# First attention of a fused network on one core: tiles 3 to 7 get split queries and keys turned by DMA transposes, tiles 0 to 2 by TensorE

## What was changed

Tiles 0 to 2 keep the transposes of TensorE. For tiles 3 to 7 the sync engine issues one DMA transpose of the split queries into QT and one of the split keys into K2; the stages q and k (TensorE transpose, then copy) are gone for them. For the DMA transpose the key tile KS grows to four places of 64 columns per key head, with the keys written by GpSimd to places 0 and 3 and zeros elsewhere, set once by a new stage z. K2 has its two middle axes exchanged, so that the second operand of the scores is read in two runs of 64 columns. YS, YG and ACC of the last layer now lie in KS. The scheduler gets the new stages, other costs and other urgencies (the table of urgencies, all of whose values differ, is left out), so the order of all engines' stages is written anew.

```diff
+BY_PE = 3
...
+    "const": dict(z="pool 1.8", i="pool 2.2", m="pool 4.9", g="pool 4.9"),
+    "attn0": dict(c="pool 2.3", v="dve .83 pool .56", ln="dve 2.47", q="pe .45 act 1.02", k="pe .45 dve 1.41", tq="sp 2.2", tk="sp 2.2",
...
+    "attn1": dict(kv="pe 1.07 act 1.2 dve .42 pool 1.54", k="sp 2.2", v="dve .83 pool .55", ln="dve .41",
+                  x="pe .23 act .37", w="pe .87 dve 2.34", q="sp 2.2", s="pe .6 dve .69",
...
-LOADED = {("attn1", "k"): 21.0, ("attn0", "c"): 4.6, ("attn0", "b"): 12.0, ("ffn0", "u"): 23.0, ("attn1", "kv"): 9.0, ("ffn1", "z"): 33.0,
+LOADED = {("attn1", "k"): 28.0, ("attn0", "tq"): 28.0, ("attn0", "tk"): 28.0, ("attn0", "c"): 4.6, ("attn0", "b"): 12.0, ("ffn0", "u"): 23.0, ("attn1", "kv"): 9.0, ("ffn1", "z"): 33.0,
...
-LAND = {("attn1", "k"): 3.2, ("attn1", "q"): 3.2}
+LAND = {("attn0", "tq"): 2.4, ("attn0", "tk"): 2.6, ("attn1", "k"): 2.3, ("attn1", "q"): 2.3}
...
-SWITCH = 4397.5
-CHANGE = 98.8
-SLACK = {"act": 0.2, "dve": 0.356, "pe": 0.001, "pool": 2.535, "sp": 0.192}
+SWITCH = 12396.8
+CHANGE = 244.4
+SLACK = {"act": 0.2, "dve": 0.151, "pe": 0.064, "pool": 0.216, "sp": 0.391}
...
-        for i in range(2):
-            add(a("q", i), a("ln"))
-        add(a("k"), a("c"))
+        by_pe = t < BY_PE
+        if by_pe:
+            for i in range(2):
+                add(a("q", i), a("ln"))
+            add(a("k"), a("c"))
+        else:
+            add(a("tq"), a("ln"))
+            add(a("tk"), a("c"))
+            if t == BY_PE:
+                need(a("c"), ("const", 0, "z", 0))
         for c in range(4):
-            add(a("s", c), a("k"), a("q", c // 2))
+            add(a("s", c), *([a("k"), a("q", c // 2)] if by_pe else [a("tk"), a("tq")]))
...
-            for later, first in (("c", ("k", 0)), ("v", ("ln", 0)), ("ln", ("q", 1)), ("q", ("n", 0)), ("k", ("s", 3)),
-                                 ("s", ("o", 0)), ("b", ("o", 0))):
+            before = (("k", 0), ("q", 1)) if t - 2 < BY_PE else (("tk", 0), ("tq", 0))
+            for later, first in (("c", before[0]), ("v", ("ln", 0)), ("ln", before[1]), ("q" if by_pe else "tq", ("n", 0)),
+                                 ("k" if by_pe else "tk", ("s", 3)), ("s", ("o", 0)), ("b", ("o", 0))):
...
-    for name in "img":
+    for name in "imgz":
...
-        KS = sb("KS", [P, 2, NKV0, 64], bf16)
+        KS = sb("KS", [P, 2, NKV0, 4, 64], bf16)
...
-        A1, YS, YG = A0[:, :, :, :].rearrange("p a b s -> p (a b) s"), sb("YS", [P, 2, GT], fp32), sb("YG", [P, 2, GT], fp32)
-        ACC = sb("ACC", [P, GT], fp32)
+        A1 = A0[:, :, :, :].rearrange("p a b s -> p (a b) s")
+        ROOM = KS[:, :, :, :, :].rearrange("p t k q c -> p (t k q c)").bitcast(fp32)
+        YS, YG = (ROOM[:, j * 2 * GT:(j + 1) * 2 * GT].rearrange("p (j r) -> p j r", r=GT) for j in range(2))
+        ACC = ROOM[:, 4 * GT:5 * GT]
...
+        def turned0(eng, sems, t):
+
+            eng.wait_ge(sems[t % 2], 16 * len(range(BY_PE + (t - BY_PE) % 2, t + 1, 2)))
...
+            def turn_queries0(t, _):
+
+                sp.wait_ge(qs_ready, t + 1)
+                if t >= 2:
+
+                    filled(sp, "attn0", t - 2, "n", 0)
+                sp.dma_start(QT[:, t % 2, :, :], flat(QS[:, t % 2, :, :]), transpose=True).then_inc(ld_qt[t % 2], 16)
+
+            def turn_keys0(t, _):
+
+                sp.wait_ge(ks_ready, t + 1)
+                if t >= 2:
+
+                    filled(sp, "attn0", t - 2, "s", 3)
+                sp.dma_start(K2[:, t % 2, :, :, :, :].rearrange("p k h b s -> p (k h) (b s)"), flat(KS[:, t % 2, :, :, :]),
+                             transpose=True).then_inc(ld_k2[t % 2], 16)
...
-                    filled(pool, "attn0", t - 2, "k", 0)
+                    if t - 2 < BY_PE:
+                        filled(pool, "attn0", t - 2, "k", 0)
+                    else:
+                        turned0(pool, ld_k2, t - 2)
                 key = C[:, t, :].rearrange("p (k d) -> p k d", d=HD0)
                 rest = KR[:, t % 2, :].rearrange("p (k d) -> p k d", d=HD0)
+                places = 1 if t < BY_PE else 2
+
+                def wide(ap):
+                    return ap.unsqueeze(2).to_broadcast([P, NKV0, places, HD0])
 
                 def column(s):
-                    return KS[:, t % 2, :, s * HD0:(s + 1) * HD0]
-                link(nc.gpsimd.tensor_copy(column(0), key))
-                link(nc.gpsimd.tensor_tensor(rest, key, column(0), ALU.subtract))
-                nc.gpsimd.tensor_copy(column(3), key)
-                nc.gpsimd.tensor_copy(column(5), key)
-                link(nc.gpsimd.tensor_copy(column(1), rest))
-                nc.gpsimd.tensor_copy(column(4), rest)
-                nc.gpsimd.tensor_tensor(column(2), rest, column(1), ALU.subtract).then_inc(ks_ready, 1)
+                    return KS[:, t % 2, :, 0:3 * places - 2:3, s * HD0:(s + 1) * HD0]
+                link(nc.gpsimd.tensor_copy(column(0), wide(key)))
+                link(nc.gpsimd.tensor_tensor(rest, key, KS[:, t % 2, :, 0, 0:HD0], ALU.subtract))
+                nc.gpsimd.tensor_copy(column(3), wide(key))
+                nc.gpsimd.tensor_copy(column(5), wide(key))
+                link(nc.gpsimd.tensor_copy(column(1), wide(rest)))
+                nc.gpsimd.tensor_copy(column(4), wide(rest))
+                nc.gpsimd.tensor_tensor(column(2), wide(rest), column(1), ALU.subtract).then_inc(ks_ready, 1)
+
+            def zeros0(*_):
+
+                for part in range(2):
+                    link(nc.gpsimd.memset(KS[:, part, :, 1:4, :].rearrange("p k q c -> p k (q c)").bitcast(u32), 0))
...
-                    filled(dve, "attn0", t - 2, "q", 1)
+                    if t - 2 < BY_PE:
+                        filled(dve, "attn0", t - 2, "q", 1)
+                    else:
+                        turned0(dve, ld_qt, t - 2)
...
-                    ins = nc.vector.tensor_copy(K2[rows, t % 2, :, :, half, :], b[:, :].bitcast(bf16)[rows, :].rearrange(
+                    ins = nc.vector.tensor_copy(K2[rows, t % 2, :, half, :, :], b[:, :].bitcast(bf16)[rows, :].rearrange(
...
-                                                  KS[:, t % 2, kv, :], identb[:, :])
+                                                  KS[:, t % 2, kv, 0, :], identb[:, :])
                 ins.then_inc(done, 1)
 
             def scores0(t, c):
 
                 b, done = claim(pe, "attn0", t, "s", c)
-                if c == 0:
-                    read_out(pe, "attn0", t, "k", 0)
-                read_out(pe, "attn0", t, "q", c // 2)
+                if t < BY_PE:
+                    if c == 0:
+                        read_out(pe, "attn0", t, "k", 0)
+                    read_out(pe, "attn0", t, "q", c // 2)
+                elif c == 0:
+                    turned0(pe, ld_k2, t)
+                    turned0(pe, ld_qt, t)
                 for i in range(4):
                     pair_ = 4 * c + i
                     for bt in range(2):
                         ins = mm(b[bt * S:(bt + 1) * S, i * P:(i + 1) * P], QT[:, t % 2, pair_, bt * S:(bt + 1) * S],
-                                 flat(K2[:, t % 2, pair_ // 2, bt, :, :]))
+                                 K2[:, t % 2, pair_ // 2, :, bt, :])
...
```

More of the change, by code:

```diff
@@ L70 @@
 COST = {
-    "const": dict(i="pool 2.2", m="pool 4.9", g="pool 4.9"),
-    "attn0": dict(c="pool 2.3", v="dve .83 pool .56", ln="dve 2.47", q="pe .45 act 1.02", k="pe .45 dve 1.41",
+    "const": dict(z="pool 1.8", i="pool 2.2", m="pool 4.9", g="pool 4.9"),
+    "attn0": dict(c="pool 2.3", v="dve .83 pool .56", ln="dve 2.47", q="pe .45 act 1.02", k="pe .45 dve 1.41", tq="sp 2.2", tk="sp 2.2",
                   s="pe .25 dve 1.41", e="act .63", b="act .55", p="pe .47 act .59", o="pe 1.0 act .59",
                   n="pe .45 dve 1.47"),
-    "attn1": dict(kv="pe 1.07 act 1.2 dve .42 pool 1.54", k="sp .5", v="dve .83 pool .55", ln="dve .41",
-                  x="pe .23 act .37", w="pe .87 dve 2.34", q="sp .5", s="pe .6 dve .69",
+    "attn1": dict(kv="pe 1.07 act 1.2 dve .42 pool 1.54", k="sp 2.2", v="dve .83 pool .55", ln="dve .41",
+                  x="pe .23 act .37", w="pe .87 dve 2.34", q="sp 2.2", s="pe .6 dve .69",
                   m="dve .38 pe .1 act .25", p="pe .85 act .6", o="pe .5 act .37", n="pe .45 dve .71",
@@ L586, in chunk_used @@
                 filled(eng, "ffn1", g, "y", EXPERTS.index(e))
+        ld_qt = [sem(f"ld_qt{j}") for j in range(2)]
+        ld_k2 = [sem(f"ld_k2{j}") for j in range(2)]
+        ks_zeroed = sem("ks_zeroed")
         ld_kt1 = [sem(f"ld_kt1{j}") for j in range(2)]
@@ L712, in store @@
                 sp.dma_start(out[t * P:(t + 1) * P, :], X[:, t, :]).then_inc(stored, 16)
-            run("sp", {("attn1", "k"): turn_keys1,
+            run("sp", {("attn0", "tq"): turn_queries0, ("attn0", "tk"): turn_keys0, ("attn1", "k"): turn_keys1,
                        ("attn1", "q"): turn_queries1, ("ffn1", "st"): store})
@@ L865, in _ @@
             nc.gpsimd.memset(mhalf[:, :], -0.5)
```

(6 more changed lines are left out.)

## What the kernel has to compute

```python
def _L0_xattn_ref(q, k, v):            # q: (16, 64, 256), k = v: (16, 64, 64)
    H, KV = (32, 8)
    D = E // H                          # 8
    G = H // KV
    qh = q.reshape(B, S, KV, G, D).transpose(0, 2, 3, 1, 4)
    kh = k.reshape(B, S, KV, D).transpose(0, 2, 1, 3)
    vh = v.reshape(B, S, KV, D).transpose(0, 2, 1, 3)
    scores = jnp.einsum('bkgsd,bktd->bkgst', qh, kh) / math.sqrt(D)
    weights = jax.nn.softmax(scores, axis=-1)
    out = jnp.einsum('bkgst,bktd->bkgsd', weights, vh)
    ...

x = x + _L0_xattn_ref(_layernorm(x), ctx_512, ctx_512)
x = x + _L0_ffn_ref(_layernorm(x), ...)
x = x + _L1_xattn_ref(_layernorm(x), ctx_512, ...)
x = x + _L1_ffn_ref(_layernorm(x), ...)
```

## The kernel as it stood

| what | value |
|---|---|
| median time | 383.46 us |
| profiled execution: time, span | 384.61 us, 382.7 us |
| TensorE busy | 349.9 us, 91% |
| VectorE busy | 229.6 us, 60% |
| ScalarE busy | 187.6 us, 49% |
| GpSimd busy | 92.5 us, 24% |
| chain that ended last | PE 79%, DVE 13%, issue 3% |

### Profiler output for the unedited kernel

The page is one execution under the profiler, slowest core; times in us unless marked ns, Lnnn a source line. Parts: engine busy times, 40 slices in busy tenths (PEclk is TensorE's granted clock), DMA queues, the critical chain, the costliest instruction groups (busy, mean ns, idle before and its releaser), DMA issues.

```text
span 382.7 us, 8774 instructions
## 1 busy us (share of the span) xinstructions
PE 349.9 (91%) x3512; PEld 286.1 (75%) x3512; DVE 229.6 (60%) x596; ACT 187.6 (49%) x389; POOL 92.5 (24%) x173
## 2 busy tenths in 40 slices
PE   1966599999999998999999999999999999995995
PEld 0554498888888787778888878887778778873883
DVE  6989957868779712586365658541656475254024
ACT  1666725746552344553125651358564684663462
POOL 7768103222222130252153172200050000100000
PEclk9969859999999999999999999999999999997799
DMA  9999000000002300054100050500058000000000
GB/s 179 416 377 243 1 2 2 2 0 3 2 0 46 67 2 3 0 106 92 27 0 4 0 111 4 108 0 3 2 113 136 2 4 27 2 1 27 2 0 28
DMA packets 41496, 20.52 MB, mean 54 GB/s; under 512 B 37744, under 2 KB 40048, under 8 KB 40688
## 3 DMA queue, kind: packets, MB, share of 16 engines
q1 hardware_dynamic: 41456, 19.96, 21.4%
HBM read 10.52 MB, written 1.05 MB: 30 GB/s over the span
## 4 chain that ended last, share of the span: by engine, by line
PE 79%; DVE 13%; issue 3%; ACT 2%; POOL 2%; DVEq 0%; POOLq 0%
PE Y L1274 27%; PE H L1274 23%; PE S L1274 19%; PE S L1315 4%; PE S L1339 2%; DVE PT L1042 2%; DVE MN L1041 2%; PE S L1282 1%; DVE K L1028 1%; PE S L1291 1%; PE S L1430 1%; PE S L1348 1%; DVE QS L1018 1%; DVE R L1083 1%; ACT YS L847 0%
## 5 line engine op out<-in xcount | busy, mean ns | idle before, releaser
L1274 PE MATMUL H<-XT,WF 128*128 128x256 f32 x256 | 60.5, 384 | 0.0
L1274 PE MATMUL Y<-WP,A 128*128 128x256 f32 x256 | 59.9, 382 | 0.0
L1274 PEld LDWEIGHTS Y<-WP,A 128*128 128x128 f32 x256 | 47.2, 190 | 6.6 <-issue 0.6
L921 POOL TENSOR_TENSOR A<-R 128x512 f32<-128x512 f32 x32 | 33.5, 1047 | 77.2 <-ACT R L801 69.9
L829 ACT ACTIVATE A<-H,B 128x256 f32<-128x256 f32 x84 | 35.4, 472 | 33.4 <-PE H L1274 33.2
L1274 PEld LDWEIGHTS H<-XT,WF 128*128 128x128 f32 x256 | 46.9, 190 | 6.3
L1274 PE MATMUL Y<-A,W 128*128 128x256 f32 x168 | 46.3, 392 | 0.5 <-DVE YG L1227 0.4
L1274 PE MATMUL H<-CD,W 128*128 128x256 f32 x168 | 44.5, 397 | 1.7 <-ACT CD L818 1.7
L1227 DVE TENSOR_TENSOR YG<-YS,Y 128x256 f32<-128x256 f32 x32 | 13.5, 421 | 49.8 <-ACT YS L847 49.6
L801 ACT ACTIVATE R<-H 128x512 f32<-128x512 f32 x32 | 19.1, 596 | 43.4 <-PE H L1274 40.0
L1274 PEld LDWEIGHTS H<-CD,W 128*128 128x128 f32 x168 | 32.3, 199 | 8.0 <-issue 2.9
(11 more groups left out here) (190 smaller groups left out, 606.3 us busy)
## 6 DMA issues: line engine op xcount, KB each, us to landing
W<-in_w SPq DMA_DIRECT2D x2, 1344.0 KB, 11.0
WF<-in_wf SPq DMA_DIRECT2D x2, 1024.0 KB, 7.6
WP<-in_wp SPq DMA_DIRECT2D x2, 1024.0 KB, 9.7
X<-in_x SPq DMA_DIRECT2D x8, 128.0 KB, 8.3
out_dram<-X SPq DMA_DIRECT2D x8, 128.0 KB, 1.7
CD<-in_ctx_in SPq DMA_DIRECT2D x2, 256.0 KB, 5.5
C<-in_ctx_in SPq DMA_DIRECT2D x1, 256.0 KB, 3.2
CT<-in_ctxT SPq DMA_DIRECT2D x1, 256.0 KB, 4.1
```

Source lines behind the costliest of these rows:

```text
L921: nc.gpsimd.tensor_tensor(flat(A0[:, n % 2, :, :]), R0[:, n % 2, :], R0[:, n % 2, :], ALU.mult).then_inc(a0_ready, 1)
L1274: return nc.tensor.matmul(o, a, b, start=start, stop=stop, skip_group_check=shared)
```

## Forecast, written ahead of the run

VectorE was taken to bound the kernel up to 47.7 us, TensorE from there to 160 us. The sum was 383.5 - 5.9 (TensorE transposes) - 0.5 (opening) = 377.1 us; predicted 377 us, between 372.5 and 382.5.

## Timing with the edit

Run time went down by 2.6%.

| what | before | after |
|---|---|---|
| median time | 383.82 us (382.23 to 384.52) | 374.19 us (372.52 to 374.69) |
| ratio, 95% interval | | 0.974 (0.970 to 0.979) |
| profiled execution: time, span | 384.61, 382.7 us | 374.63, 372.8 us |
| TensorE busy, idle (span less busy) | 349.9, 32.8 us | 342.8, 30.0 us |

The kernel is 2.6% faster, 9.6 us, over four executions of each. The span of the profiled executions fell by 9.9 us: 7.1 us of TensorE's busy time and 2.8 us of its idle time. The busy time of a single profile also holds how long TensorE's clock was low, so this split is a rough one.

What follows compares the result with a forecast made beforehand.

Steps and rivals of the forecast that it cites:

- TensorE is the bound and its time is the gain: From 47.7 to 160 us TensorE is full; removing 1.47 us of transposes for each of four tiles gains 5.9 us.
- The rewritten order: Second attention and last layers: less attention work of tiles 3 to 7 before them; some us either way, none summed.
- The rival: In-order DMA queue shared with second attention: late transposes hold up scores, about 386 us; chance of a slower kernel 0.10.
- The opening: Up to 47.7 us, VectorE-bound: tile 3 loses key copies, up to 1.4 us, but its query DMA is slower; counted 0.5 us.

## Looking back

### Why the prediction was right, and by which step it was too small

The kernel went from 383.8 to 374.2 us where 377 was forecast, inside the range of 372.5 to 382.5. The main cause of the gain: behind the opening TensorE sets the pace, and the transposes of tiles 3 to 7 left it. With the same transposes put back into the kernel after, as work that nothing reads, the stretch from the first product of the first feed-forward layer to the first product of the last layer took 5.2 to 5.9 us more (187.8 and 188.5 us in two profiles, 182.6 us without them). The rest of the 9.6 us, some 4 us, came with the order of stages that was made anew around their absence.

**TensorE is the bound and its time is the gain** (forecast: 5.9 us, four tiles behind the opening at 1.47 us each). The mechanism held, and that the size came out is in part luck, as two errors cancel. In the kernel before more than four tiles' worth stood behind the opening: all ten sets of queries of tiles 3 to 7 (the first at 61.06 us) and four of the five sets of keys, 6.8 us at the same prices. And not all of what is taken out is gained: the unread transposes of tiles 4 to 7 take 6.2 us and lengthen their stretch by 4.4 us, the same in two profiles at full clock. TensorE was busy for 180.44 of 180.64 us there with them and for 175.03 of 176.27 us without, so 1.0 us of what left came back as idle time. The whole kernel took 377.75 us with the unread transposes, 3.6 us more by medians, but executions of one kernel differ by as much with their clock. How much is gained hangs on the order: with seven eighths of those transposes cut from the kernel before and its order kept, the kernel gained 2.8 us (ratio 0.993), and the stretch from the first feed-forward product to the last layer 2.2 us of the 5.0 us cut there, at equal clocks. Behind it a wait of 1.2 us for a DMA transpose of the second attention came up, and 0.9 us more of waits for ScalarE's copies.

**The rewritten order "can change this by some us either way"** was given zero in the sum. This is the term that was too small: some 4 us of the gain, 9.6 less 5.9 or 5.2 us, are not TensorE's transposes. By medians it is more, as the kernel after with the unread transposes is still 7.0 us faster than the kernel before (ratio 0.980, 0.974 to 0.986), though TensorE turns as much; the clocks of the executions keep the two figures apart, and the size is known to some 3 us only. The new order alone does not explain it: with all tiles turned by TensorE in full, and every other stage in the order of after, the kernel took 387.5 us (ratio 1.005). Two things lie between this run and the one with unread transposes. Each tile fills three PSUM banks with turned queries and keys, copies them out, and its scores wait for the copies. And four sets of transposes, those of tile 3 and the keys of tile 4, stand ahead of the first feed-forward product, three of them where TensorE's clock was low (16 of keys took 1.07 us there and 0.64 us at full clock). That product then starts 5.3 to 7.9 us later than with the unread transposes. From 60 to 160 us TensorE was idle for 3.76 us, 2.25 us of it before one set of queries, for a PSUM bank that VectorE still had to empty; with the unread transposes it was full there. So, as far as this one placement shows, the gain of the order went with the stages that left; which share is owed to the banks, to the copies, to the low clock and to the place in which I put the stages back was not separated. Shrinking the copies in the old order gained nothing (382.15 against 381.98 us). Neither was a new search for an order with all tiles on TensorE tried, so how good such an order can be is open.

**The rival, that late DMA transposes hold up the scores.** It did not happen in this order: the new transposes land 4.2 to 4.6 us after their issue for the keys and at most 5.9 us for the queries, and TensorE waits 0.2 us in all for any DMA transpose behind 160 us and none before. The page "DMA: Bandwidth & Descriptors" of the Trainium skill (section Rules for kernel authors) says to issue a DMA early and wait on its semaphore late, so that its fixed cost overlaps; the trace agrees with that rule. The rival is real in another order: with the scheduler numbers of before the same instructions took 389.06 us (ratio 1.007), 3.8 us of it in waits for DMA transposes of the second attention and 5.8 us in waits for ScalarE. The price that the prediction gave this rival, about 386 us if each tile costs TensorE 2 us beyond the 1.5 us saved, doesn't add up: a net loss of 2 us in each of five tiles is 393.5 us, and 386 us is what a wait of 2 us a tile in all would give.

**The opening** (forecast: 0.5 us). VectorE's busy time up to 47.7 us fell from 41.89 to 40.10 us and TensorE's stayed, 27.39 and 27.47 us. How much of this reached the end isn't shown, since the granted clock of that stretch differs as well, 0.90 and 0.84. Two executions of one kernel, that with the unread transposes, had 0.80 and 0.86 over the first 60 us and differ by 3.1 us in time, so the opening of single profiles can't carry a term of half a microsecond. The term may well be larger than forecast: the first feed-forward product starts at 57.50 us, against 61.51 us before, though the clock over the first 60 us was lower (0.77 against 0.83). But 73 TensorE instructions fewer stand in front of it, and only 40 of them are transposes of tiles 3 and 4, so part of the 4.0 us is work moved to later; the share of the opening is open.

### What to carry to other kernels

Where one engine is full, how much of a removed stage's time is gained hangs on the order of the rest: with the old order kept, 5.0 us less work behind the opening gave 2.2 us; in an order made for it, 6.2 us gave 4.4 us. Count what a stage holds (here three PSUM banks a tile and the waits for their copies) beside what it computes; its share was not measured alone here. A DMA transpose of some 4 us held TensorE up nowhere in the first attention where its tile was prepared early, and the same instructions were no gain in an order made with other numbers, so its gain can't be judged with the order of another set of stages.

To price a small change, put the removed work back in the same order and compare the time between the same two instructions at the same clock: for four tiles two profiles gave 4.4 us both times, where medians and mean clocks gave between 3.6 and 6.9 us for five.

### What the runs showed of the hardware

Executions of one kernel on one chip differ, and for the most part with the mean granted clock: the kernel before took 381.6 to 387.0 us, at means between 0.951 and 0.969. In every profile the clock falls to 0.5, the lower of its two levels (1.2 and 2.4 GHz), twice in the opening, where TensorE is idle for much of the time (busy for 27.47 of 47.70 us in the kernel after), and one to three times more behind 290 us. How long it stays there varies. The page "TensorE: Matmul & The Clock Gate" of the Trainium skill (section Part 1) also has the clock at these two levels; the 2 us stretches of the traces agree, with 0.50 and 1.00 except where a change falls inside one. In the kernel after TensorE was busy for 10.00 us of 10.00 from 48 to 58 us and the clock stood at 0.50:

```profile
48.00:58.00 10.00, 10.00 (x48) 9.91 (x49) 7.49 (x26) 3.23 (x6) 3.61 (x9) 0.50 0.29 54
```

So a comparison of variants moves by about 3 us with how long the clock stays low in the opening: the two profiles of the kernel with unread transposes differ by 3.1 us, and their first feed-forward products by 2.6 us. The mean clock does not settle it, as two executions of that kernel at 0.973 took 375.7 and 379.6 us.
